# Five shared PSUM banks for scores and transposes in a fused attention kernel, with a new order inside each step

**Trace summary.** The page is one execution under the profiler, slowest core; times in us unless marked ns, Lnnn a source line. Parts: engine busy times, 40 slices in busy tenths (PEclk is TensorE's granted clock), DMA queues, the critical chain, the costliest instruction groups (busy, mean ns, idle before and its releaser), DMA issues. The chain is left out here.

```text
span 2239.5 us, 50457 instructions
## 1 busy us (share of the span) xinstructions
PE 2086.5 (93%) x14448; PEld 1907.3 (85%) x14448; DVE 1730.7 (77%) x4804; ACT 1359.7 (61%) x3239; POOL 1101.4 (49%) x1080
## 2 busy tenths in 40 slices
PE   6849999999999999999999999999999999999868
PEld 6848888898888888888888888888888898888668
DVE  7857778777777787788777777787887777777666
ACT  6725666666656656666656666666666666666444
POOL 4445555545544555555445444555555445544133
PEclk9969999999999999999999999999999999999879
DMA  5562111111213111111212111111221111111054
GB/s 185 198 209 74 45 40 42 39 42 47 78 37 86 47 47 42 46 41 42 74 51 69 42 47 47 47 47 42 83 81 39 39 47 43 38 41 47 10 175 156
DMA packets 107735, 148.41 MB, mean 66 GB/s; under 512 B 10752, under 2 KB 71936, under 8 KB 106752
## 3 DMA queue, kind: packets, MB, share of 16 engines
q1 hardware_dynamic: 104768, 136.88, 21.7%
q10 hardware_dynamic: 2880, 10.49, 1.4%
HBM read 76.02 MB, written 20.97 MB: 43 GB/s over the span
## 5 line engine op out<-in xcount | busy, mean ns | idle before, releaser
L1024 ACT ACTIVATE probs<-ps_s,neg_max 128x512 f32<-128x512 f32 (+3 forms) x768 | 442.3, 579 | 431.9 <-DVE neg_max L1144 431.7
L1151 DVE TENSOR_TENSOR pt_lo<-ps_t,pt_hi 128x512 fp32r<-128x512 f32 (+3 forms) x768 | 425.1, 553 | 353.8 <-ACT pt_hi L1031 345.5
L956 POOL TENSOR_TENSOR qk_lo<-qk_raw,qk_hi 128x512 fp32r<-128x512 f32 x256 | 328.3, 1293 | 504.3 <-ACT qk_hi L1008 504.3
L1031 ACT ACTIVATE pt_hi<-ps_t 128x512 fp32r<-128x512 f32 (+3 forms) x768 | 374.2, 492 | 244.5 <-PE ps_t L1308 244.0
L1308 PE MATMUL ps_t<-idn,probs 128*128 128x128 f32 x2304 | 383.2, 277 | 32.7 <-ACT probs L1024 28.1
L1308 PEld LDWEIGHTS ps_t<-idn,probs 128*128 128x128 f32 x2304 | 266.4, 140 | 86.4 <-ACT probs L1024 59.0
L1138 DVE TENSOR_REDUCE part_max<-ps_s 128x1 f32<-128x512 f32 (+3 forms) x640 | 334.3, 522 | 0.5 <-PE ps_s L1298 0.4
L1298 PE MATMUL ps_s<-qk_hi 128*128 128x512 f32 (+3 forms) x768 | 304.3, 396 | 9.0 <-issue 7.7
L1319 PE MATMUL ps_c<-pt_hi,v_hi 128*128 128x512 f32 (+3 forms) x776 | 272.4, 351 | 28.5 <-DVE pt_lo L1151 28.5
L1319 PE MATMUL ps_c<-pt_lo,v_hi 128*128 128x512 f32 (+3 forms) x776 | 270.5, 349 | 0.0
L1319 PE MATMUL ps_c<-pt_hi,v_lo 128*128 128x512 f32 (+3 forms) x776 | 270.3, 348 | 0.0
(11 more groups left out here) (120 smaller groups left out, 5688.5 us busy)
## 6 DMA issues: line engine op xcount, KB each, us to landing
qk_raw<-rot SPq DMA_DIRECT2D x256, 128.0 KB, 2.3
qk_raw<-qk_raw SPq DMA_DIRECT2D x128, 128.0 KB, 2.2
raw_q<-in_L_attn_Wq_dram SPq DMA_DIRECT2D x34, 256.0 KB, 2.6
raw_k<-in_L_attn_Wk_dram SPq DMA_DIRECT2D x34, 256.0 KB, 2.5
raw_v<-in_L_attn_Wv_dram SPq DMA_DIRECT2D x33, 256.0 KB, 2.6
raw_o<-in_L_attn_Wo_dram SPq DMA_DIRECT2D x32, 256.0 KB, 2.7
x<-x SPq DMA_DIRECT2D x16, 512.0 KB, 3.8
ffn_x_in<-in_L_attn_x_dram ACTq DMA_DIRECT2D x10, 512.0 KB, 4.3
```

Source lines behind the costliest of these rows:

```text
L956: pool.tensor_tensor(qk_lo[:, kind, h, toks], qk_raw[:, kind, h, toks], f(qk_hi[:, kind, h, toks]), ALU.subtract).then_inc(qk_lo_done, 1)
L1024: act.activation(probs[:, s % 2, CH * c:CH * c + k], ps_s[:, ci % 3, 0:k], ACT.Exp, bias=neg_max[:, s % 4:s % 4 + 1], accum_out=den[:, h, ...
L1031: act.activation(pt_hi[i // 4][:, 4 * c:4 * c + k // P, P * (i % 4):P * (i % 4) + P], ps_t[:, ci % 2, 0:k].rearrange("p (j q) -> p j q", q ...
L1151: dve.tensor_tensor(pt_lo[i // 4][:, at[0], at[1]], ps_t[:, ci % 2, 0:k].rearrange("p (j q) -> p j q", q=P), f(pt_hi[i // 4][:, at[0], at[ ...
```

**Old kernel.**

| | us |
|---|---|
| median of 3 runs | 2241.18 |
| lowest and highest | 2240.47, 2242.33 |
| the profiled execution's span | 2239.5 |
| TensorE (PE) busy | 2086.5 (93%) |
| VectorE (DVE) busy | 1730.7 (77%) |
| ScalarE (ACT) busy | 1359.7 (61%) |
| GpSimd (POOL) busy | 1101.4 (49%) |

**Reference program.**

```python
x = x + 0.5 * ffn(layernorm(x))            # 4 "experts" by token position, SiLU gate
h = layernorm(x)
q, k, v = rope(split(h @ Wq)), rope(split(h @ Wk)), split(h @ Wv)    # 16 heads of 128
scores = einsum('bhqd,bhkd->bhqk', q, k) / sqrt(128)
scores = where(causal, -1e30, scores)
ctx = einsum('bhqk,bhkd->bhqd', softmax(scores), v)
x = x + merge(ctx) @ Wo
x = x + 0.5 * ffn(layernorm(x))
```

**Change tried.** The score banks and the transpose banks become one ring of five. A chunk's transposes are written into the bank that held its scores, once the exponential has read them, and the bank is free when `pt_lo` has been written. Before, a score bank was free after the exponential of three chunks back, and a transpose bank after the `pt_lo` of two chunks back. The order in a step changes on three engines: TensorE multiplies both chunks of row s+1 before it adds to the context and transposes row s, with both chunks' transposes together; VectorE takes the maxima of both chunks before both `pt_lo`; ScalarE takes `ctx_hi` ahead of both `pt_hi`. In steps 5, 9 and 13, which fill no projection of the next pair, the output projection is ahead of the second score chunk and the transposes; in the others it is behind the transposes. The rotary products of step 4 are no longer held to the end of the step.

```diff
 CTX_LO_DONE_CREDIT = 1
-EXP_DONE_CREDIT = 3
+EXP_DONE_CREDIT = 1
 INNER_DONE_CREDIT = 2
...
 P_TURNED_CREDIT = 3
-PT_LO_DONE_CREDIT = 2
+PT_LO_DONE_CREDIT = 5
 XNT_STORED_CREDIT = 32
...
 NCHUNK = sum(len(chunks(s)) for s in range(STEPS))
+SBANKS = 5
+def score_bank(ci):
+    return ci % SBANKS
+def bank_before(ci):
+    if ci >= SBANKS:
+        return ci - SBANKS
+    return max(c for c in range(NCHUNK) if score_bank(c) == score_bank(ci)) - NCHUNK
 QK_ORDER = [("q", 0), ("q", 1), ("k", 0), ("k", 1), ("q", 2), ("q", 3), ("k", 2), ("k", 3)]
...
 QK_BEFORE = 4
-LATE_PRODUCTS = (4,)
 EARLY_CONTEXT = (7, 15)
...
         rden = sb("rden", [P, 2, NT])
-        ps_s = ps("ps_s", [P, 3, CH])
-        ps_t = ps("ps_t", [P, 2, CH])
+        ps_s = ps("ps_s", [P, SBANKS, CH])
         ps_c = ps("ps_c", [P, CH])
...
                 for ci, c, k in chunks(s):
-                    act.activation(probs[:, s % 2, CH * c:CH * c + k], ps_s[:, ci % 3, 0:k], ACT.Exp,
+                    act.activation(probs[:, s % 2, CH * c:CH * c + k], ps_s[:, score_bank(ci), 0:k], ACT.Exp,
                                    bias=neg_max[:, s % 4:s % 4 + 1],
...
                 act.activation(pt_hi[i // 4][:, 4 * c:4 * c + k // P, P * (i % 4):P * (i % 4) + P],
-                               ps_t[:, ci % 2, 0:k].rearrange("p (j q) -> p j q", q=P), ACT.Copy).then_inc(pt_hi_done, 1)
+                               ps_s[:, score_bank(ci), 0:k].rearrange("p (j q) -> p j q", q=P), ACT.Copy).then_inc(pt_hi_done, 1)
             def ctx_high(n, k):
...
                         exps(m, nxt)
+                    if s in EARLY_CONTEXT:
+                        ctx_high(n, s // 4)
                     for ci, c, k in chunks(s):
-                        if c and s in EARLY_CONTEXT:
-                            ctx_high(n, s // 4)
                         pt_high(n, s, ci, c, k)
...
                     dve.sem_inc(dve_own, 1)
-                    own = ps_s[:, ci % 3, k - P:k]
+                    own = ps_s[:, score_bank(ci), k - P:k]
                     dve.tensor_tensor_reduce(own, own, msk[:, :], 1.0, -3e38, ALU.add, ALU.max,
...
                 if k:
-                    dve.tensor_reduce(part_max[:, s % 2, at:at + 1], ps_s[:, ci % 3, 0:k], AX.X, ALU.max)\
+                    dve.tensor_reduce(part_max[:, s % 2, at:at + 1], ps_s[:, score_bank(ci), 0:k], AX.X, ALU.max)\
                        .then_inc(part_done, 1)
...
                 dve.wait_ge(pt_hi_done, NCHUNK * n + ci + 1)
-                dve.tensor_tensor(pt_lo[i // 4][:, at[0], at[1]], ps_t[:, ci % 2, 0:k].rearrange("p (j q) -> p j q", q=P),
+                dve.tensor_tensor(pt_lo[i // 4][:, at[0], at[1]], ps_s[:, score_bank(ci), 0:k].rearrange("p (j q) -> p j q", q=P),
                                   f(pt_hi[i // 4][:, at[0], at[1]]), ALU.subtract).then_inc(pt_lo_done, 1)
...
                 last.then_inc(out_added, 1)
+            def out_step(n, b, s, kind_of_body):
+                w = OUT_FILLS[s]
+                if w % 2 == 0:
+                    dve.wait_ge(rden_done, 4 * n + w // 2 - 1 + RDEN_BEFORE)
+                if w in (4, 6):
+                    dve.wait_ge(x_in[w // 2 - 2], 16 * b + 16)
+                add_out(n, w, kind_of_body == "final")
             def body(n, b, kind_of_body):
...
                         part_maxima(m, nxt, 0)
-                    if s in QKV_FILLS and QKV_FILLS[s][0] != "v" and s not in LATE_PRODUCTS and kind_of_body != "final":
+                    if s in QKV_FILLS and QKV_FILLS[s][0] != "v" and kind_of_body != "final":
                         products(n + 1, QK_ORDER.index(QKV_FILLS[s]))
-                    work = chunks(s)
-                    pt_low(n, s, *work[0])
+                    if s in OUT_FILLS and s not in QKV_FILLS:
+                        out_step(n, b, s, kind_of_body)
                     if len(chunks(nxt)) > 1:
...
                         ctx_low(n, s // 4)
-                    if len(work) > 1:
-                        pt_low(n, s, *work[1])
-                    if s in OUT_FILLS:
-                        w = OUT_FILLS[s]
-                        if w % 2 == 0:
-                            dve.wait_ge(rden_done, 4 * n + w // 2 - 1 + RDEN_BEFORE)
-                        if w in (4, 6):
-                            dve.wait_ge(x_in[w // 2 - 2], 16 * b + 16)
-                        add_out(n, w, kind_of_body == "final")
+                    for work in chunks(s):
+                        pt_low(n, s, *work)
+                    if s in OUT_FILLS and s in QKV_FILLS:
+                        out_step(n, b, s, kind_of_body)
                     if s % 4 == 3 and s not in EARLY_CONTEXT:
...
                         reciprocal(n, {4: 0, 8: 1, 12: 2, 15: 3}[s])
-                    if s in QKV_FILLS and QKV_FILLS[s][0] != "v" and s in LATE_PRODUCTS and kind_of_body != "final":
-                        products(n + 1, QK_ORDER.index(QKV_FILLS[s]))
             scale_q(0)
...
                 ci, c, k = chunks(s)[which]
-                pe.wait_ge(exp_done, NCHUNK * n + ci - 2 + EXP_DONE_CREDIT)
+                pe.wait_ge(pt_lo_done, NCHUNK * n + bank_before(ci) + 1 + PT_LO_DONE_CREDIT)
                 j = 0
...
                                     qk_hi[:, 1, h, CH * c:CH * c + k], qk_lo[:, 1, h, CH * c:CH * c + k]):
-                    last = pe.matmul(ps_s[:, ci % 3, 0:k], q, kk, start=j == 0, stop=j == 2)
+                    last = pe.matmul(ps_s[:, score_bank(ci), 0:k], q, kk, start=j == 0, stop=j == 2)
                     j += 1
...
                 pe.wait_ge(exp_done, NCHUNK * n + ci + 1 + EXP_DONE_CREDIT)
-                pe.wait_ge(pt_lo_done, NCHUNK * n + ci - 1 + PT_LO_DONE_CREDIT)
                 for j in range(k // P):
-                    last = pe.transpose(ps_t[:, ci % 2, P * j:P * j + P], probs[:, s % 2, CH * c + P * j:CH * c + P * j + P], idn[:, :])
+                    last = pe.transpose(ps_s[:, score_bank(ci), P * j:P * j + P], probs[:, s % 2, CH * c + P * j:CH * c + P * j + P], idn[:, :])
                 last.then_inc(p_turned, 1)
...
                     context(h, 0, (i - 4,))
+            def out_step(n, s, kind_of_body):
+                w = OUT_FILLS[s]
+                if w % 2 == 0:
+                    pe.wait_ge(ctx_lo_done, 4 * n + w // 2 + CTX_LO_DONE_CREDIT)
+                if w == 4:
+                    pe.wait_ge(w_lo_done, W_BEFORE + 4 * n + (1 if kind_of_body == "final" else W_INDEX["o"] + 1))
+                if kind_of_body == "final":
+                    bank_free_alone(n, w)
+                else:
+                    bank_free(n, "o", w)
+                fill_out(w, kind_of_body == "final")
             def body(n, b, kind_of_body):
...
                         fill(n + 1, kind, idx)
+                    if s in OUT_FILLS and s not in QKV_FILLS:
+                        out_step(n, s, kind_of_body)
+                    if len(chunks(nxt)) > 1:
+                        scores(m, nxt, 1)
                     if i % 4:
                         add_context(n, h, i)
-                    turn(n, s, 0)
-                    if len(chunks(nxt)) > 1:
-                        scores(m, nxt, 1)
-                    if s in OUT_FILLS:
-                        w = OUT_FILLS[s]
-                        if w % 2 == 0:
-                            pe.wait_ge(ctx_lo_done, 4 * n + w // 2 + CTX_LO_DONE_CREDIT)
-                        if w == 4:
-                            pe.wait_ge(w_lo_done, W_BEFORE + 4 * n + (1 if kind_of_body == "final" else W_INDEX["o"] + 1))
-                        if kind_of_body == "final":
-                            bank_free_alone(n, w)
-                        else:
-                            bank_free(n, "o", w)
-                        fill_out(w, kind_of_body == "final")
-                    if len(chunks(s)) > 1:
-                        turn(n, s, 1)
+                    for which in range(len(chunks(s))):
+                        turn(n, s, which)
+                    if s in OUT_FILLS and s in QKV_FILLS:
+                        out_step(n, s, kind_of_body)
                     if i % 4 == 0:
```

**After the run.** Change in run time: -1.6%.

The changed kernel takes 2206.5 us (median of 4 runs, 2206.5 to 2208.1), where the kernel before took 2241.8 us on the same chip: the ratio is 0.9843, with a 95% interval of 0.9829 to 0.9857. The time falls by 35 us.

The account below looks back on a forecast made before the run. The prediction took TensorE to set the pace in attention, with only its waits removable. From 2241 us it took 35 for exponentials and 3 for transpose banks and added 6 of new waits: 2209 us, 8 times in 10 between 2186 and 2238.

Parts of the forecast that it names:

- The bound put on it: TensorE in attention: busy 1877 of 1950 us, so at most about 73 us can be taken, only from its waits.
- The wait for exponentials: Transposes on TensorE waiting for their exponentials, 25.9 us by matmul records and 56.2 by weight loads: most of it goes.
- a wait of 0.22 us: Sample of a first transpose's wait, placed in row 12: three moved score multiplies would cover its 0.22 us.
- The size of the gain: TensorE in attention: some 35 us saved on transposes waiting for exponentials, plus 3.4 us on waits for a transpose bank.
- the new bank wait: Score multiplies on TensorE, their bank held until pt_lo is written: 6 us of new waits allowed with five banks.
- The context's wait for `pt_lo` in step 8: Context multiply on TensorE, 0.9 us once per pair of heads: its 28.5 us stay, the order being nearly as before.
- The way to slower: VectorE meets transposes last and falls behind; score multiplies wait 0.3 us each for pt_lo, giving 2280 us; slower: 0.15.

**Why the prediction was right in its total and wrong in three of its terms.**

The kernel became 35 us faster because of the new order of the work, not because of the shared banks. With the old banks and the new order the kernel took 2180.6 us, 61 us less than the kernel before; with the shared banks and the old order it took 2239.3 us, 2 us less. The shared banks, as the change lays them out, gave about 36 us back: with the same order and one other map of chunks to banks the kernel took 2171.4 us, 0.9681 of the time before, where the changed kernel has 0.9843 (2206.5 us).

What bounds the kernel. The prediction said that TensorE sets the pace and that only its waits can be taken. This held: the busy time of the weight loads is the same before and after (1907.3 and 1907.7 us), and the gains and losses are waits that single steps lost or got. The bound put on it, 73 us of idle time in the records of the multiplies, was the wrong one to lean on, though. The fastest kernel of the study is 72 us faster, while that idle time fell by no more than 30 us (to 1881 - 1838 = 43 us). Modelled ends hide part of a wait.

The wait for exponentials. The prediction said that scores made earlier and transposes made later take most of it away. This was right: it went from 25.9 to 3.0 us by the multiplies and from 56.2 to 5.1 us by the weight loads. The cause is as told: a transpose waits for an exponential, that for the maximum on VectorE, and that for the second score chunk. As a sample the prediction took a wait of 0.22 us, which it placed in row 12; that transpose, at 1101.53 us of the trace before, is of row 4. In row 12 the kernel before waited once in 32 pairs, while 63 of the 66 waits of the multiplies stand in rows 4 and 5. Both engines share in the gain. With TensorE's old order and the new one on VectorE and ScalarE alone, the kernel took 2214.5 us, so about half of it needs TensorE to turn its order round. With one `pt_lo` put back ahead of the maxima on VectorE, and the rest of the change in place, it took 2291.4 us, so TensorE's new order does harm where VectorE's does not go with it.

The size of the gain was the first wrong term. The prediction put 35 us on this wait, between the two figures of the trace, and 3.4 us on the transpose banks, 38 us together. Without the new bank wait the kernel is 72 us faster (2171.4 us, where the kernel before took 2243.2 beside it). Three parts of this were missed. The gains in steps 4, 5 and 15, where 52 of the 56.2 us of the weight loads' wait stood, are 1.5 us in a pair of heads, an estimate of 48 us in 32 pairs: the higher figure was the better one. Steps 0 and 8 gained 0.6 us in a pair, some 19 us more, which are not this wait. And some of the gain lies in the pairs at the ends of batches and in the last one, 6.5 us in the last pair of the changed kernel alone, where no projection covers a wait. The idle time before the transposes' weight loads, with all that ended it, comes near the whole: it fell from 86.4 to 17.6 us, which is 69 us, where the spans of the two profiled executions differ by 68.

The context's wait for `pt_lo` in step 8 was the second wrong term. The prediction said that these 28.5 us stay, as the order around steps 7 and 8 is nearly as before. By its record the wait is 23.7 us, but step 8 became 0.39 us shorter in a pair, some 12 us in all. With the banks alone step 8 took 4.64 us, with the order alone 4.36, and 4.69 before, so it is the order. Which piece of it is open: step 7 does have a new one, `ctx_hi` ahead of both `pt_hi` on ScalarE and `ctx_lo` ahead of both `pt_lo` on VectorE, but with that and TensorE's old order step 8 took 4.96 us. With the old banks and the new order the context's wait shrinks to 9.6 us, while the wait of the transposes for a bank grows to 12.7: step 8 takes 4.36 us there and 4.30 with the ring, so much the same delay is booked at another instruction.

The new bank wait was the third wrong term, and the step of the reasoning that failed. The prediction said that with five banks a whole set of other multiplies lies between a transpose and the scores that want its bank, and allowed 6 us. That is true for a distance of five chunks. At the end of a pair it is four, since 24 chunks are no multiple of five, and there nothing lies between: TensorE waited 1.08 us by the multiplies, and step 14 took 1.33 us more. The waits sum to 38.4 us, of which 33.6 stand at this place, in 31 waits. Two runs show that the distance is the cause. With the short distance moved to chunks 5 to 8, step 14 was back at 3.94 us and step 4 grew from 3.82 to 5.25 us, with a time of 2214.7 us. With it moved to chunks 13 to 16, where a whole step or more lies between the last use of a bank and the next, no step of a pair grew by over 0.1 us and the time was 2171.4 us.

So the sum came out within 3 us of the measured 2206.5 by luck, because two errors were nearly equal: 34 us too little gain (38 against 72), and 30 us too little loss (6 against 36).

The way to slower, that VectorE falls behind with the transposes last in its step, did not happen. Its idle time for `pt_hi` fell from 342.7 to 140.1 us. Much of this came back as other waits, 76.9 us for `ctx_hi` and 74.4 us for scores, where it had been 5.6 and 6.2; in all, its idle time over attention fell from 421 to 350 us. In a milder form the fear was real at one place, the end of the pair. The kernel with one `pt_lo` back in its old place shows what this path costs where the orders do not fit: it is 50 us slower than the kernel before.

The clock is at most a small part of it. Its mean grant was 0.979 before, 0.981 in the changed kernel and 0.980 in the fastest one, all in the profiled executions; of the changed kernel, executions at 0.981 and at 0.984 took 2208.1 and 2206.5 us, 1.6 us apart.

**What to carry to other kernels.**

When a ring of buffers starts again with every round of a loop, work out for each item which one last had its buffer, over the end of the round too; where the count of items is no multiple of the ring, one stretch is a place short, and it belongs where the items are far apart in time. In this kernel, moving the consumer late on one engine paid only when nothing urgent stood behind it on the next engine: turn both orders together, and test each half alone. To size what TensorE can win, read the idle time before its weight loads with all its releasers and step by step, and tell a shared bank map and an order apart before crediting either.

**What the runs showed of the hardware.**

The waits repeat from pair to pair: step 14 of the changed kernel took between 5.270 and 5.273 us in all of its 26 ordinary pairs, and step 12 4.44 us in every kernel. So a wait of 0.4 us in one step can be read from one profiled execution, and an experiment can be judged by its step table where totals differ by less than 1%.

A round trip from the start of a row's last transposes over `pt_hi` and `pt_lo` to the multiply that takes the bank was 2.01 us with seven transposes (1431.04 to 1433.05), of which the two operations on the first chunk take about 1.3 us, by 0.60 us for the eviction on ScalarE and 0.69 us for the subtraction on VectorE that a chunk of 512 columns took in the kernel before.

The Trainium skill, "Perfetto Trace Analysis", section "Optimization Strategy", reads a gap that repeats for a stretch of the kernel as a possible sign that there are too few buffers for the next tile. Here such a gap, 1.08 us in each pair, went away with the same five banks in another map, so the trace agrees that the buffer is what is waited for, but not that there were too few.

A busy time is not always the same work taking the same time. VectorE's rose from 1730.7 to 1769.6 us with 4804 instructions in both kernels, and 30 us of this stand in the records of one small operation, the sum of the denominators (`den_sum`, 128x4, 64 times), which took 654 ns each before and 1120 ns in the changed kernel. No run shows why.
